# A residual transposed back, with its mean as a bias, in place of a centring matrix

**Trace summary.** The page is one execution under the profiler, slowest core; times in us unless marked ns, Lnnn a source line. Parts: engine busy times, 40 slices in busy tenths (PEclk is TensorE's granted clock), DMA queues, the critical chain, the costliest instruction groups (busy, mean ns, idle before and its releaser), DMA issues.

```text
span 496.3 us, 5840 instructions
## 1 busy us (share of the span) xinstructions
PE 412.0 (83%) x1634; PEld 241.7 (49%) x1634; DVE 320.5 (65%) x812; ACT 198.7 (40%) x647; POOL 222.7 (45%) x230
## 2 busy tenths in 40 slices
PE   5799899868999996867969963799999993579990
PEld 2233333323444441334536652477777772457880
DVE  1016151240599952834899969999999964999920
ACT  2222222121234430122434710397778763168650
POOL 4000000000057213776304777277787777788420
PEclk9999999996999997796998988599999997769996
DMA  9999999989999999999998467387778786566400
GB/s 276 385 413 407 411 411 411 393 290 412 411 398 387 408 391 414 404 404 407 405 377 317 164 197 242 117 260 256 239 250 284 249 274 229 187 210 197 161 32 24
DMA packets 54545, 150.20 MB, mean 303 GB/s; under 512 B 14654, under 2 KB 19518, under 8 KB 54512
## 3 DMA queue, kind: packets, MB, share of 16 engines
q1 hardware_dynamic: 25376, 69.35, 36.4%
q0 software_dynamic: 20064, 59.62, 34.9%
q10 hardware_dynamic: 9072, 20.84, 10.8%
HBM read 137.50 MB, written 21.11 MB: 320 GB/s over the span
## 4 chain that ended last, share of the span: by engine, by line
PE 35%; SPq 16%; DMA 16%; DVE 11%; POOL 9%; issue 8%; ACT 3%; POOLq 0%; DVEq 0%
DMA arena<-in_adj_dram 12%; SPq L439 12%; PE bank L623 10%; PE bank L698 6%; PE bank L714 6%; POOL arena L547 6%; PE bank L599 4%; PE bank L679 4%; DVE row L1172 3%; PE bank L711 3%; SPq L448 3%; DVE lg L1175 2%; ACT arena L880 2%; DMA row_x<-in_x_dram,near 2%; POOL out_dram L554 2%
## 5 line engine op out<-in xcount | busy, mean ns | idle before, releaser
L547 POOL DMA_INDIRECT arena<-kv_table,near x114 | 124.1, 1088 | 74.5 <-issue 44.0
L623 PE MATMUL bank<-w,xT 128*128 128x512 f32 x256 | 117.9, 605 | 1.7 <-DMA w<-in_L_gnn_Wks_dram 1.7
L1003 DVE MAX8 keys<-bank 128x8 int32<-128x128 f32 x112 | 24.9, 285 | 102.3 <-PE bank L602 102.3
L599 PE MATMUL bank<-arena,digit 128*128 128x512 bf16 x224 | 60.9, 417 | 29.0 <-POOL arena L511 15.3
L880 ACT ACTIVATE arena<-arena,pr 128x64 f32<-128x64 f32 x296 | 73.3, 335 | 0.0
L1172 DVE TENSOR_TENSOR row<-arena,bank 128x1024 f32<-128x1024 f32 (+4 forms) x32 | 64.4, 2013 | 13.4 <-DMA arena<-kv_table,near 12.2
L623 PEld LDWEIGHTS bank<-w,xT 128*128 128x128 f32 x256 | 47.4, 195 | 50.2 <-issue 49.6
L838 ACT COPY row<-bank 128x512 f32<-128x512 f32 x64 | 37.5, 586 | 72.9 <-PE bank L623 71.8
L698 PE MATMUL bank<-ident,arena 128*128 128x128 f32 x456 | 61.6, 290 | 6.1 <-DVE arena L1224 5.7
L1175 DVE TENSOR_REDUCE lg<-row 128x16 f32<-128x1024 f32 (+4 forms) x32 | 64.6, 2020 | 1.1
L714 PE MATMUL bank<-wo_sb,oT_sb 128*128 128x256 f32 x256 | 62.7, 388 | 0.0
(11 more groups left out here) (103 smaller groups left out, 402.3 us busy)
## 6 DMA issues: line engine op xcount, KB each, us to landing
arena<-in_adj_dram SPq DMA_DIRECT2D x128, 512.0 KB, 18.4
kv_table<-row ACTq DMA_DIRECT2D x32, 512.0 KB, 8.2
row_x<-in_x_dram ACTq DMA_DIRECT2D x31, 128.0 KB, 6.6
arena<-kv_table,near POOLq DMA_INDIRECT x114, 5.3
w<-in_L_gnn_Wks_dram SPq DMA_DIRECT2D x2, 256.0 KB, 4.2
w<-in_L_gnn_Wvs_dram SPq DMA_DIRECT2D x2, 256.0 KB, 5.1
w<-in_L_gnn_Wqs_dram SPq DMA_DIRECT2D x2, 256.0 KB, 17.3
wo_sb<-in_L_gnn_Wo_dram SPq DMA_DIRECT2D x1, 512.0 KB, 7.2
```

Source lines behind the costliest of these rows:

```text
L547: nc.gpsimd.indirect_dma_start(gathered(t)[:, a, :], None, kv[:, :], bass.IndirectOffsetOnAxis(ap=near[:, place, 1 + a:2 + a], axis=0), bo ...
L599: last = nc.tensor.matmul(packed_ps, digit[:, k, :], halves[:, k * BANK:(k + 1) * BANK, 1], start=(k == 0), stop=False)
L623: last = nc.tensor.matmul(banks[KV + 2 * (n % 2) + j][:], xT[:, n % 2, c, :], w[:, c, j * HK:(j + 1) * HK], start=(c == 0), stop=(c == DC ...
```

**Starting point.**

| quantity | value |
|---|---|
| time, median of 3 runs (lowest, highest) | 498.43 us (496.92, 499.63) |
| the profiled execution's own time | 498.1 us |
| its span | 496.3 us |
| granted TensorE clock, mean | 0.916 of full |
| PE busy | 412.0 us (83%) |
| VectorE busy | 320.5 us (65%) |
| ScalarE busy | 198.7 us (40%) |
| GpSimd busy | 222.7 us (45%) |
| L711 matmuls, 128 records | 21.6 + 12.8 us |

**Computes.**

```python
def gnn(x, adj, Wks, Wqs, Wvs, Wo):      # x 4096 x 256, adj 4096 x 4096, about 2 edges a row; 8 heads of 64
    adj = jnp.maximum(adj, jnp.eye(n))
    keys = jnp.einsum('nj,hjk->hnk', x, Wks)
    queries = jnp.einsum('nj,hjk->hnk', x, Wqs)
    values = jnp.einsum('nj,hjk->hnk', x, Wvs)
    atts = jnp.einsum('hqk,hmk->hqm', queries, keys) / 64 ** 0.5
    atts = jax.nn.softmax(atts - 1e16 * (1.0 - adj)[None], axis=-1)
    return jnp.einsum('hqm,hmk,hko->qo', atts, values, Wo)
y = x + gnn(x, adj, Wks, Wqs, Wvs, Wo)
out = (y - mean(y)) / sqrt(var(y) + 1e-5)     # over the 256 columns
```

**Patch.** The residual was x^T times a 256 x 256 matrix I - 1/256. Now two transposes by the identity put x back into the bank, and x^T times a column of -1/256 puts minus the mean of x into column 256 of the same bank. ScalarE copies that column out, uses it as the bias of the squares, multiplies it by the row's scale, and uses the product as the bias of the last activation.

```diff
-            nc.gpsimd.memset(center[:], -1.0 / D).then_inc(center_flat, 1)
-            pool.wait_ge(center_flat, 1)
-            for c in range(DC):
-                part = center[:, c, c * P:(c + 1) * P]
-                nc.gpsimd.affine_select(out=part, in_=part, compare_op=ALU.not_equal, fill=1.0 - 1.0 / D, base=0,
-                                        pattern=[[-1, P]], channel_multiplier=1).then_inc(center_ok, 1)
+            nc.gpsimd.memset(share[:], -1.0 / D).then_inc(share_ok, 1)
...
+        def mean_ps_of(t):
+            return banks[Y_PS[t % 2]][:, D:D + 1]
...
                 for c in range(DC):
-                    nc.tensor.matmul(y_ps_of(t), x_turned(t)[:, c, :], center[:, c, :], start=(c == 0), stop=False)
+                    nc.tensor.matmul(y_ps_of(t)[:, c * P:(c + 1) * P], x_turned(t)[:, c, :], ident[:], start=(c == 0),
+                                     stop=False, is_transpose=True)
+                for c in range(DC):
+                    nc.tensor.matmul(mean_ps_of(t), x_turned(t)[:, c, :], share[:], start=False, stop=False)
...
-                nc.scalar.activation(joined_sb[:, r, :], y, ACT.Square, accum_out=squares[:, q, :]).then_inc(squares_ok, 1)
+                nc.scalar.copy(means[:, q, :], mean_ps_of(t)).then_inc(mean_ok, 1)
+                act.wait_ge(mean_ok, t + 1)
+                nc.scalar.activation(joined_sb[:, r, :], y, ACT.Square, bias=means[:, q, 0:1],
+                                     accum_out=squares[:, q, :]).then_inc(squares_ok, 1)
...
-                nc.scalar.activation(joined_sb[:, r, :], y, ACT.Copy, scale=rs4[:, q, 0:1]).then_inc(normed, 1)
+                nc.scalar.activation(shift[:, q, :], means[:, q, :], ACT.Copy, scale=rs4[:, q, 0:1]).then_inc(shift_ok, 1)
+                act.wait_ge(shift_ok, t + 1)
+                nc.scalar.activation(joined_sb[:, r, :], y, ACT.Identity, scale=rs4[:, q, 0:1],
+                                     bias=shift[:, q, 0:1]).then_inc(normed, 1)
```

More of the change, by code:

```diff
@@ L183, in graph_attention_resnorm_kernel @@
         squares = sb("squares", [P, SIDES, 1])
-        center = sb("center", [P, DC, D])
+        share = sb("share", [P, 1])
+        means = sb("means", [P, SIDES, 1])
+        shift = sb("shift", [P, SIDES, 1])
         wo_mean = sb("wo_mean", [P, HC])
@@ L276, in graph_attention_resnorm_kernel @@
         y_ps = sem("y_ps")
-        center_flat = sem("center_flat")
-        center_ok = sem("center_ok")
+        share_ok = sem("share_ok")
+        mean_ok = sem("mean_ok")
+        shift_ok = sem("shift_ok")
         wo_summed = sem("wo_summed")
@@ L722, in _ @@
             pe.wait_ge(wo_ok, 1)
-            pe.wait_ge(center_ok, DC)
+            pe.wait_ge(share_ok, 1)
             pe.wait_ge(kv_copied, 2 * T)
```

**Estimate beforehand.** The prediction took PE's chain to bound the gathered stage from about 320 to 359 and 453 to 480 us. Terms +0.5 +0.5 +0.5, less about 0.3, gave about +1.2 us: 499.6 us, range 497.0 to 503.2 us.

**After the run.** The kernel now needs 0.56% more time.

Over 20 runs each the changed kernel took 502.10 us (499.04 to 504.48) and the kernel before 500.15 us (496.92 to 503.16). The ratio is 1.0056, 95% interval 1.0034 to 1.0078: slower by 2.8 us (0.0056 x 500.15); the two medians alone differ by 1.95 us. A second comparison on another occasion gave 1.0016 (0.9987 to 1.0046), 0.8 us. One of the nine, the second of the changed kernel, is of an execution of 506.8 us, the slowest of its twelve, so only steps inside a stage are read from it.

The account below looks back on a forecast made before the run.

Parts of the forecast that it names:

- second twelve-row tile: Tile at about 443 us, where the norm and 32 scalings hold the last transposes: a loss of +0.5 us.
- last norm: The norm before the last scatter, where ScalarE is the path: a loss of +0.5 us.
- five-row tiles: Four tiles, ScalarE's 6.6 us nearly filling PE's 6.8: about +0.2 us each, partly under GpSimd's gathers; +0.5 in the sum.
- low clock: Stretches at low clock or in earlier loads: a gain of about 0.3 us, subtracted from the sum.
- PE's saving is worth nothing: Gathered stage: a shorter residual (0.86 us) turns into a wait for ScalarE's copy; 0 to 0.1 us a tile.
- The one-column loads: PE's mean product: four more f32 weight loads, 190 ns each; block about 0.6 us if half hides, 0.98 if none.
- ScalarE's longer norm: Each norm gains a one-column copy, the shift and two semaphore waits: about 0.5 us a tile, hidden in most tiles.

**Why the prediction was right, and where it was wrong.**

The change replaced PE's product of x with a 256 x 256 centring matrix by two transposes and a one-column product, and ScalarE applied the mean as a bias. The forecast was +1.2 us, 499.6 us, in a range of 497.0 to 503.2 us; 502.1 us was measured, with before at 500.15 us on the same count: +2.8 us by the ratio of 1.0056. The forecast had put the change within half a per cent; the loss came out just beyond that. The time lies inside the stated range, but with some luck: of the sum's +0.5 (second twelve-row tile), +0.5 (last norm), +0.5 (five-row tiles) and -0.3 us (low clock), the first two were too small, the third was not paid and the fourth had the wrong sign. A tile is 128 nodes; an n-row tile has n gathered rows of keys and values for each node. A step is the time from one tile's copy of the summed values, by ScalarE, to the next tile's.

**PE's saving is worth nothing: right.** PE's residual product, 0.86 us a tile, stood in the 0.87 us between the last transpose and the projection, in which ScalarE copies the transposed sum that the projection needs. With the new block a four-row tile took 6.35 us, as before; with the residual deleted it took 6.41 us. This is the main reason why there is no gain to set against the losses.

**The one-column loads: mid-range.** The forecast was a block of 0.6 to 0.98 us. The weight loads of transposes and products together ran from 344.18 to 344.93 us, 0.75 us, against 0.73 us for the four loads of the product that they replaced.

**ScalarE's longer norm: right in kind, too small.** About 0.5 us a tile was forecast, from the durations of small activations. It was 0.70 us: the two wide activations also became 85 and 90 ns longer with a bias operand. It is paid in full at two places, both forecast: at the second twelve-row tile (10.53 to 11.22 us) and in the last norm (2.30 to 3.00 us). With the two biases, the column copy and the shift added to the kernel before, both were there; with PE's new block and the old norm, neither. Together 1.4 us. A third place was not forecast: the first twelve-row tile's step is held by the norm in the same way when the clock is back early (below).

**Five-row tiles: wrong.** A loss of 0.2 us in each, +0.5 us after cover, was in the sum. Two of these tiles did become longer, by 0.4 to 0.6 us (6.99 to 7.41 and 6.78 to 7.39 us), the one between them shorter (6.50 to 5.91 us), and the whole stretch between the copies at 330.52 and 409.94 us grew by 0.5 us (79.42 to 79.94). But this stretch lies inside GpSimd's unbroken run of gathers from 331 to 420 us, which decides when the second twelve-row tile starts. With ScalarE's additions doubled, its copies were 5.7 us late near the end of that run, and the run was not longer (88.20 against 88.69 us). The error was to read the chain's switch to GpSimd at 359 us as the start of its rule; GpSimd had been running without a pause since 331 us.

**Low clock: the step that failed, with the wrong sign.** A gain of about 0.3 us was forecast from low-clock stretches and earlier loads. Instead the granted clock came back later after PE's pause near 318 us: with the new block or none before it, the eight projection matmuls after that pause took 3.75 to 3.76 us in four profiles of four; with the old product, or the new one widened to nearly its length, 1.89 to 3.20 us in five of five. In two profiles PE resumed (320.77 and 320.91 us) and the clock fell (322.2 and 322.3 us) at nearly the same time; the clock was back at 325.7 us in the kernel before and at 329.1 us in the changed one. For the step to the first twelve-row tile this is 12.13 and 12.46 us against 10.52 and 11.09 us, a difference of means of 1.5 us, and it delays GpSimd's run. Widening the mean product to 160 columns, work that nobody uses, brought the projection to 2.30 us and the step to 11.22 us, 1.1 us less than the mean of the changed kernel's two. At 11.22 us it is no longer the clock that holds the step but ScalarE's longer norm; so about 0.4 of the 1.5 us would stay with the clock back early. Whether the new block delays the clock by its shorter products or because some of them are transposes is not shown.

So the main cause of the outcome has two parts of similar size: 1.4 us of ScalarE's longer norm at two places on the path, and about 1.5 us ahead of GpSimd's run, most of it late clock. Their sum is 2.9 us. The steps are shown; that they add up in the total is not. The total was 2.8 us slower in one comparison and 0.8 us in the other; PE's new block alone gave a ratio of 1.0016, ScalarE's longer norm alone 1.0020, the wide version 1.0023, and none of the three is clear of no change.

Nor are these the only differences between the profiles. Between the first two, 3.9 us apart, 0.5 us had arisen before 320 us, the step to the first twelve-row tile took 1.6, GpSimd's run 1.0 (89.69 against 88.69 us), the two places of the norm 1.4, and 0.6 us was won back at 442 us, where 20 transposes met a higher clock (3.88 against 4.52 us). GpSimd's run was 88.20 to 90.07 us in the five profiles with the old or the widened product and 89.69 to 90.67 us in the other four; whether it depends on the block or on chance stays open.

**What to carry to other kernels.**

Before an engine's work is made shorter, look for what runs beside it: PE's work that filled the wait for ScalarE's copy was free here, and what moved to ScalarE was not, at the places where ScalarE holds the path. Price an activation by its operands too: a bias made each wide one here 85 to 90 ns longer. On PE, an instruction that only fills a gap may still be worth its place right after a pause, when the granted clock is at half: 160 unused columns made one step about 1.1 us shorter here, though the total did not resolve it.

**What was not expected of the hardware.**

Leaving the residual out, which took PE's busy time from 412.0 to 391.9 us, made the kernel slower, 1.0044 (1.0008 to 1.0080), with three projections at 1.2 GHz (3.75 us each) where the first profile of the kernel before had 1.89 us each. The Trainium skill, "TensorE: Matmul & The Clock Gate", section "What's actually happening", calls the point at which the clock rises variable from run to run. The two profiles of the kernel before agree: the clock rose 3.6 us after PE resumed in one and 4.9 us in the other.

The block that was replaced held two matmuls of 256 columns, the new one two transposes and two matmuls of one column. The Trainium skill, "TensorE: Matmul & The Clock Gate", section "Part 4: PE-mode transpose", says that transposes do not count as busy for the clock in the way that matmuls do. The rows speak only for keeping the clock up: in the kernel before, through the 48 transposes from 325.13 us on, 5.35 us of little else, it stayed at 1.00. Whether transposes help to raise it was not tried.

```profile
325.00:327.00 2.00, 2.00 (x21) 2.00 (x20) 2.00 (x2) 2.00 (x9) 1.70 (x2) 1.00 0.78 231
327.00:329.00 2.00, 2.00 (x20) 2.00 (x19) 1.97 (x2) 2.00 (x10) 1.54 (x2) 1.00 0.82 231
```
